# Two-layer model, state-space stage: batches projected during the gather, chunk rotation two steps sooner, B and C on GpSimd

**Profile.** How to read it: one execution, slowest core, us unless ns; L and a number is a source line. 1 busy time by engine, 2 the same in 40 slices (tenths; PEclk the granted TensorE clock), 3 DMA queues, 4 the chain that set the end, 5 groups by cost and what they waited for, 6 DMA issues and landing times. The chain is left out here.

```text
span 711.3 us, 14472 instructions
## 1 busy us (share of the span) xinstructions
PE 521.8 (73%) x4826; PEld 380.1 (53%) x4826; DVE 413.3 (58%) x1177; ACT 285.9 (40%) x740; POOL 288.9 (41%) x390
## 2 busy tenths in 40 slices
PE   5477888687879899999500498999889689996000
PEld 3233444344454799999400364455556589996000
DVE  6598676283237566666255466564746446665247
ACT  4315565265825055555400355131222156664000
POOL 6205555174820354442166527254112424440663
PEclk9855899699978799999855699695998689999555
DMA  4840415440024022222211260000002013231222
GB/s 107 91 90 14 83 23 70 138 137 3 2 77 117 19 55 59 61 61 50 56 48 48 57 236 0 1 0 1 1 1 60 26 34 68 68 64 41 49 61 70
DMA packets 42563, 39.98 MB, mean 56 GB/s; under 512 B 9292, under 2 KB 34844, under 8 KB 42492
## 3 DMA queue, kind: packets, MB, share of 16 engines
q1 hardware_dynamic: 34844, 27.49, 15.7%
q0 software_dynamic: 5248, 10.40, 7.5%
q10 hardware_dynamic: 2400, 1.18, 0.6%
HBM read 23.94 MB, written 8.56 MB: 46 GB/s over the span
## 5 line engine op out<-in xcount | busy, mean ns | idle before, releaser
L1240 POOL DMA_INDIRECT xin<-token_rows,token x82 | 78.6, 959 | 133.3 <-PE banks L925 46.4
L934 PE MATMUL banks<-xTt,W1s 128*128 128x128 f32 x828 | 107.4, 278 | 0.0
L934 PEld LDWEIGHTS banks<-xTt,W1s 128*128 128x128 f32 x828 | 100.5, 194 | 0.0
L678 ACT ACTIVATE PT<-banks 128x1024 f32<-128x1024 f32 (+1 forms) x80 | 67.3, 851 | 34.0 <-PE banks L499 33.1
L597 DVE TENSOR_REDUCE mx<-banks 128x4 f32<-128x768 f32 x64 | 59.2, 950 | 19.1 <-PE banks L472 18.8
L737 POOL TENSOR_SCALAR_AFFINE_SELECT PT<-PT 128x512 f32<-128x512 f32 (+1 forms) x64 | 40.5, 632 | 55.5 <-ACT PT L678 55.4
L1160 DVE COPY W1s<-W1x 128x774 f32 (+1 forms) x82 | 41.2, 502 | 31.1 <-issue 15.0
L734 POOL TENSOR_SCALAR_AFFINE_SELECT PT<-PT 128x512 f32<-128x512 f32 (+1 forms) x64 | 40.4, 633 | 40.1 <-ACT PT L678 39.3
L1051 ACT ACTIVATE act_sb<-banks,W1s 128x128 f32<-128x128 f32 x156 | 44.6, 368 | 24.7 <-PE banks L934 17.8
L1169 DVE SCALAR_TENSOR_TENSOR act_sb<-banks,W1s,gate 128x128 f32<-128x128 f32 x129 | 37.3, 345 | 25.7 <-ACT gate L1051 24.9
L519 PE MATMUL banks<-PT,Vext 128*9 128x128 f32 x1024 | 44.7, 316 | 0.0
(11 more groups left out here) (335 smaller groups left out, 1057.5 us busy)
## 6 DMA issues: line engine op xcount, KB each, us to landing
W1x<-in_L_ffn_We SPq DMA_DIRECT2D x12, 384.0 KB
expert_rows<-y_sb SPq DMA_DIRECT2D x43, 64.0 KB
qrep<-W1x SPq DMA_DIRECT2D x42, 64.0 KB
krep<-W1x SPq DMA_DIRECT2D x42, 64.0 KB
expert_rows<-y_sb SPq DMA_DIRECT2D x39, 65.0 KB
token_rows<-X SPq DMA_DIRECT2D x8, 256.0 KB, 2.4
W1x<-in_L_ffn_w SPq DMA_DIRECT2D x1, 2048.0 KB
qrep<-m SPq DMA_DIRECT2D x96, 2.0 KB
```

The costliest lines, as they stand in the source:

```text
L678: exped(nc.scalar.activation(m["PT"][0:keys, n % 3, 4 * quad:4 * quad + 4, c0:c1].rearrange("p (o g) c -> p o g c", o=2), pair_of_banks((" ...
L934: last = nc.tensor.matmul(out[:, c * P:(c + 1) * P], lhsT=m["W1s"][:, t % DEPTH, k * P:(k + 1) * P], rhs=m["xTt"][:, t % DEPTH, :], start= ...
L1240: nc.gpsimd.indirect_dma_start(out=m["xin"][:, t % slots_n, :], out_offset=None, in_=m["x_dram"][layer][:, :], in_offset=bass.IndirectOffs ...
```

**Starting point.**

| | us |
|---|---|
| median of 3 runs | 712.55 |
| lowest, highest | 710.47, 737.73 |
| profiled execution | 713.05 |
| its span | 711.3 |
| TensorE, VectorE busy in the span | 521.8, 413.3 |
| ScalarE, GpSimd busy | 285.9, 288.9 |

**Task.**

```
proj = u @ W_in                  # z (256), x (256), Bp (64), Cp (64), dt (4), A (4), trap (4), angles (32)
Bp, Cp = layernorm(Bp) * g + b, layernorm(Cp) * g + b
DT = softplus(dd_dt + dt_bias)
phase = cumsum(angles * mean(DT))
Bp_rot, Cp_rot = rope_pairs(Bp, phase), rope_pairs(Cp, phase)
decay = exp(min(-softplus(dd_A), -1e-4) * DT)
inp = (trap * Bx + (1 - trap) * Bx_prev) * DT      # Bx = outer(x, Bp_rot)
h = decay * h + inp;  y = h . Cp_rot               # over the 512 tokens of a sequence
out = ((y + D * x) * silu(z)) @ W_out
```

**Modification.** Nothing of the arithmetic changes, only which engine does a piece and when.
- TensorE no longer waits for the gathers. It does transposes, columns, gates and inputs batch by batch as each is normalised. ScalarE follows, with a table load for Sqrt and one for Silu around each batch's root. `half_pi` is set at the start.
- The copies of `PJx` are all on ScalarE, as are those of `ACn`, `FE` and `nE`. The moments of batches 0 to 2 are taken by VectorE during the gather.
- The unit root is taken per batch, and GpSimd multiplies by it (`unit_variance`), scales and shifts every chunk, chunk 0 too, and makes `gam` and `gD`. In the scan these passes lie at the first, second and fourth step of a chunk.
- A rotation has two parts, issued at the second and third step of a chunk and before gating.

The diff, cut (also left out: the bodies of gain, shift and dots, which are those of `scale_and_shift` one by one, the removed `first_chunk`, and the bodies of `gates(b)` and `inputs(b)`, which now use two banks per batch and wait for the copies of the batch before):

```diff
-fill_count, made_count = 5, 9
+fill_count, made_count = 6, 9
 ORDER = [b * TPB + c for c in range(TPB) for b in range(BATCH)]
-Z_BANKS = (5, 7, 5, 7, 5, 7, 0, 1)
-X_BANKS = ((5, 7, 0, 1), (2, 3, 5, 7))
+Z_BANKS = (5, 7)
+X_BANKS = ((4, 6), (4, 6), (4, 6), (2, 3))
...
+            filled(g.memset(m["half_pi"][:, :], math.pi / 2))
...
-            quiet(g.memset(m["half_pi"][:, :], math.pi / 2))
-            pool.wait_ge(filled.sem, 1)
+            pool.wait_ge(filled.sem, 2)
             pool.wait_ge(spread.sem, BATCH)
...
+            def unit_root(b):
+                pool.wait_ge(v_in.sem, b + 1)
+                var = m["var"][:, of_batch(b), :]
+                v_pow(g.tensor_tensor(var, var, m["minus_half"][:, :].rearrange("p (t k) -> p t k", t=TPB), ALU.pow))
...
+            for b in range(BATCH):
+                unit_root(b)
+            def unit_variance(c):
+                tiles = of_chunk(c)
+                affine(g.tensor_tensor(BC[:, tiles, :, :], PJs[:, tiles, 0:2 * NS].rearrange("p t (k n) -> p t k n", k=2),
+                                       m["var"][:, tiles, :].unsqueeze(3).to_broadcast([P, BATCH, 2, NS]), ALU.mult))
...
             pool.wait_ge(rest, 16 * 7)
-            pool.wait_ge(lo_sb.sem, BATCH)
+            pool.wait_ge(v_pow.sem, BATCH)
+            unit_variance(0)
+            gain(0)
+            shift(0)
+            dots(0)
+            pool.wait_ge(e_sb.sem, 1)
+            coefs(g.tensor_tensor(m["gam"][:, :, :], m["ea"][:, :, :], m["ca"][:, :, :], ALU.mult))
+            pool.wait_ge(coefs.sem, 1)
+            coefs(g.tensor_tensor(m["gam"][:, :, :], m["gam"][:, :, :], m["ACn"][:, :, NH:2 * NH], ALU.add))
             pool.wait_ge(coefs.sem, 2)
+            pool.wait_ge(e_sb.sem, 3)
+            coefs(g.tensor_tensor(m["gD"][:, :, :], m["gam"][:, :, :], m["eD"][:, :, :], ALU.mult))
+            pool.wait_ge(coefs.sem, 3)
+            pool.wait_ge(in_sb.sem, 2 * BATCH)
             for i in range(TILES):
+                c, b = divmod(i, BATCH)
...
                 scaled(i, "xab", "gam", xab)
-                if i % BATCH == 0:
-                    pool.wait_ge(skipped.sem, i // BATCH + 1)
+                if i == 0:
+                    unit_variance(1)
+                if b == 0:
+                    pool.wait_ge(skipped.sem, c + 1)
                 scaled(i, "xs", "skip", xs)
-                if i % BATCH == 0 and i // BATCH + 1 < TPB:
-                    scale_and_shift(i // BATCH + 1)
-                if i == BATCH:
-                    pool.wait_ge(hi_sb.sem, 2)
-                    pool.wait_ge(hi_last.sem, 2)
+                if b == 0 and c + 1 < TPB:
+                    gain(c + 1)
+                if b == 1 and c + 1 < TPB:
+                    shift(c + 1)
+                    dots(c + 1)
+                if b == BATCH - 1 and c + 2 < TPB:
+                    unit_variance(c + 2)
...
-            pe.wait_ge(quiet.sem, 1)
             pe.wait_ge(win, 16)
             pe.wait_ge(centred.sem, 1)
...
+            for b in range(BATCH - 1):
+                transposes(b)
+                pe.wait_ge(x_sb.sem, b + 1)
+                columns(2 * b)
+                columns(2 * b + 1)
+                gates(b)
+                inputs(b)
+            pe.wait_ge(x_sb.sem, BATCH - 2)
+            spin(6, (BATCH - 1) % 2)
+            transposes(BATCH - 1)
             pe.wait_ge(last_sb.sem, 1)
...
+            columns(TILES // 2 - 2)
+            columns(TILES // 2 - 1)
+            gates(BATCH - 1)
             pe.wait_ge(last_sb.sem, 3)
-            for b in range(2):
-                inputs(b, 1)
-            spin(6, 4)
+            inputs(BATCH - 1)
             pe.wait_ge(made.sem, made_count)
             pe.wait_ge(ac.sem, 1)
...
             pe.wait_ge(sh_sb.sem, 1)
-            pe.wait_ge(lo_sb.sem, BATCH)
...
-            gates(2)
-            pe.wait_ge(e_sb.sem, 3)
-            gates(3)
+            pe.wait_ge(F_sb.sem, 2)
             pe.wait_ge(parts.sem, 1)
...
             pT_ps(last)
-            pe.wait_ge(z_sb.sem, 6)
-            for b in range(2, BATCH):
-                inputs(b, 1)
-            pe.wait_ge(z_sb.sem, 8)
-            pe.wait_ge(hi_last.sem, 2)
+            pe.wait_ge(in_sb.sem, 2 * BATCH)
+            pe.wait_ge(e_sb.sem, 3)
             pe.wait_ge(pT_sb.sem, 1)
             decays(0)
-            spin(10, 0)
+            spin(14, 0)
             turned(0)
             products(0)
-            pe.wait_ge(hi_sb.sem, 2)
+            pe.wait_ge(z_sb.sem, 2 * BATCH)
...
             gexp(s.activation(m["gexp"][:, :], m["gap"][:, :], ACT.Exp, scale=1.0 / 1.5))
             s.preload_act_table(ACT.Sqrt)
+            roots(0)
             for b in range(BATCH - 1):
...
+                s.preload_act_table(ACT.Silu)
+                x_copy(b)
+                columns(2 * b)
+                columns(2 * b + 1)
+                squares(b)
+                gates(b)
+                if b + 1 < BATCH - 1:
+                    s.preload_act_table(ACT.Sqrt)
+                    roots(b + 1)
+                inputs(b)
             s.preload_act_table_set("natural_log_exp_and_others")
+            squares(BATCH - 1)
             act.wait_ge(s_in.sem, 1)
...
-            for b in range(BATCH):
-                act.wait_ge(in_ps.sem, b + 1)
-                lo_sb(inputs(b, 0))
+            inputs(BATCH - 1)
+            act.wait_ge(sh_ps.sem, 1)
+            sh_sb(s.copy(m["ACn"][:, :, :], bank(6)[:, 0:TILES * 8].rearrange("p (t c) -> p t c", c=8)))
             act.wait_ge(sh_sb.sem, 1)
             e_sb(s.activation(m["ea"][:, :, :], m["ACn"][:, :, 0:NH], ACT.Exp))
+            act.wait_ge(cum_ps.sem, 2)
+            F_sb(s.copy(m["FE"][:, 0, :, :], bank(6)[:, 192:256].rearrange("p (t h) -> p t h", h=NH)))
+            F_sb(s.mul(m["nE"][:, :, :], bank(6)[:, 128:192].rearrange("p (t h) -> p t h", h=NH), -1.0))
             act.wait_ge(F_sb.sem, 1)
             eF_sb(s.activation(m["FE"][:, 1, :, :], m["FE"][:, 0, :, :], ACT.Exp))
             act.wait_ge(cum_ps.sem, 4)
...
             s.preload_act_table(ACT.Silu)
-            gates(2)
-            gates(3)
+            gates(BATCH - 1)
             act.wait_ge(pT_ps.sem, 1)
...
-            act.wait_ge(quiet.sem, 1)
+            act.wait_ge(filled.sem, 2)
             act.wait_ge(turn.sem, 1)
             trig(s.activation(m["ang"][:, 0, :], m["ang"][:, 2, :], ACT.Sin, scale=-TURN))
             act.wait_ge(angle.sem, 1)
...
             s.preload_act_table(ACT.Exp)
-            for b in range(2, BATCH):
-                act.wait_ge(in_ps.sem, BATCH + b + 1)
-                hi_sb(inputs(b, 1))
...
                 if part == 0:
-                    if c:
-                        dve.wait_ge(affine.sem, 2 * c)
+                    dve.wait_ge(affine.sem, 3 * c + 3)
+                    dve.wait_ge(trig.sem, 1)
+                    link(v.tensor_tensor(tmp, od, sin, ALU.mult))
+                    link(v.tensor_tensor(d1, ev, sin, ALU.mult))
+                    dve.wait_ge(trig.sem, 2)
                     link(v.tensor_tensor(d0, ev, cos, ALU.mult))
-                    link(v.tensor_tensor(tmp, od, sin, ALU.mult))
-                elif part == 1:
+                else:
                     link(v.tensor_tensor(d0, d0, tmp, ALU.subtract))
-                    link(v.tensor_tensor(d1, ev, sin, ALU.mult))
-                else:
                     link(v.tensor_tensor(tmp, od, cos, ALU.mult))
                     rotated(v.tensor_tensor(d1, d1, tmp, ALU.add))
...
                 if c == 0 and b >= 1:
                     normalise(b - 1)
+                if c == 0 and b >= 2:
+                    moments(b - 2)
...
+            moments(BATCH - 2)
             normalise(BATCH - 1)
...
-            for b in range(BATCH - 1):
-                moments(b)
+            moments(BATCH - 1)
...
-            dve.wait_ge(sh_ps.sem, 1)
-            sh_sb(v.tensor_copy(m["ACn"][:, :, :], bank(6)[:, 0:TILES * 8].rearrange("p (t c) -> p t c", c=8)))
-            moments(BATCH - 1)
-            dve.wait_ge(cum_ps.sem, 2)
-            F_sb(v.tensor_copy(m["FE"][:, 0, :, :], bank(6)[:, 192:256].rearrange("p (t h) -> p t h", h=NH)))
...
-            dve.wait_ge(e_sb.sem, 3)
-            for b in range(2):
-                dve.wait_ge(in_ps.sem, BATCH + b + 1)
-                hi_last(inputs(b, 1))
-            first_chunk()
-            dve.wait_ge(trig.sem, 2)
-            for part in range(3):
-                rotate(0, part)
-            unit_variance(1)
+            rotate(0, 0)
+            rotate(0, 1)
+            skips(0)
...
-            skips(0)
             weights(0)
             for i in range(TILES):
                 c, b = divmod(i, BATCH)
-                if b == BATCH - 1 and c + 1 < TPB:
-                    rotate(c + 1, 2)
                 if i >= 2:
                     stats(i - 2)
                 if i < STATES:
...
                     weights(i + 1)
                     if i + 1 >= BATCH:
```

(8 more changed lines are left out.)

116 lines of the change are left out of this document (30 added, 86 removed).

**Effect.** Faster: a run takes 4.2% less time than it did.

| us | before | changed |
|---|---|---|
| median (7 runs each, same chip) | 712.55 | 681.51 |
| lowest, highest | 707.41, 737.73 | 678.35, 691.47 |
| profiled execution, its span | 713.05, 711.3 | 691.47, 689.8 |

The changed kernel is faster: ratio 0.958, 95% interval [0.9532, 0.9627]. The forecast was 685. The ratios leave out executions more than 1.5% above the fastest of their kernel, so a ratio can differ from that of the medians beside it.

What follows compares the result with a forecast made beforehand. Bounds taken: TensorE's wait for the gather, VectorE's chain to the scan, then TensorE in the scan, with rotation waits and low clock. Sum 6.9+5.6-2.3+18 = 28.2 off 713.05 gives 685 us; forecast's own range 680 to 693, all runs 677 to 704.

Steps and rivals of the forecast that it cites:

- signs of being wrong: Scan low stretch over 10 us, rotation products 1 us or more, roots over 2 us late, xae after rotation's last product.
- Part 1: Gather: batches projected as they arrive, so batch 3's transposes start 6.9 us sooner; bounds 2.3 and 7.3.
- that rival: Gather: TensorE's and ScalarE's work stretches it, 3 us if each gather takes 0.1 longer, giving 688; counted within forecast's 0.79.
- the roots were to be at most 1 us late: Gather: ScalarE's square roots come on time or under 1 us late, despite four more table loads.
- Part 2: Batch 3's transposes to first state product: 5.6 us saved, less 2.3 for engines side by side and a low clock.
- the 1.7 us there: Batch 3's transposes to angle: earlier exp/ln table load, two reductions and gam products off VectorE's chain save 1.7 us.
- the term for VectorE beside GpSimd: Ahead of the scan: about 11 VectorE operations beside GpSimd work cost 0 to 3.3 us, within the 2.3 taken.
- Part 3: Scan: 6.4 us of waits go and the higher clock saves 13, less 1.4 in the first chunk: 18 us.
- The 1.4 us set aside: Scan, first chunk: VectorE with the rotation is as long as TensorE, so 1.4 us is given back.
- The clock comes up late: Rival: batches and chain run low, two of three low scan stretches return; 702 us, chance 0.10.
- The scan never leaves the low level: Rival: TensorE enters the scan low and full work doesn't lift the clock; 742 us, chance 0.05.
- The rotation was not the last: Rival: something else holds the same scan step, waits of about 1.5 us and low stretches stay; 701, chance 0.06.

Runs made afterwards that it cites:

- both edits: Kernel before, without TensorE's wait for the end of the gather and with the next chunk's rotation ahead of gating: 698.12 us, ratio 0.9717.
- The first experiment: Kernel before with one edit, TensorE's wait for the end of the gather removed: 724.42 us (702.96 to 731.37), no ratio given.
- second and third experiments: Second: kernel before with only the next chunk's rotation early, 698.59 us, ratio 0.9745. Third: changed kernel with the rotation put back late, 700.93 us, ratio 0.978.

**Why the prediction was right, point by point.**

The time and the mechanisms of the three parts were right; the sizes agree more closely than was earned. The stages of the first profile sum to 29.9 us less, against the 28.2 forecast, but those of the two later profiles of the same kernel to 23.5 and 23.3 less. Two of the four things that the prediction named as signs of being wrong also came: a rotation product of over 1 us (1.15) and a square root over 2 us behind its spread (2.3).

**Part 1 (6.9 us forecast, 7.1 measured).** Right in size and in its steps: batch 2 begins low and ends high, the fillers end as batch 3 comes. The gather isn't stretched: its 32 issues take 46.3 us before and 46.2 now, so that rival falls. One step was too kind: the roots were to be at most 1 us late, and batch 1's is 390.16-387.84 = 2.3 behind its spread, because gates and a table load stand before it; VectorE caught up before batch 3. The table load costs its 1.28 and no drain: the activation behind it starts 0.02 later, as in the earlier trace rows. So the 1380 ns of the Trainium skill (ScalarE: Activation LUTs, What ACT_TABLE_LOAD costs) is not seen here. What the forecast didn't have is that ScalarE can stall for 1 to 4 us while it works in the gather. Where it did, T3 came at 57.8 to 59.1 and the 7 us shrank to about 1 or 2 (six of the twelve profiles with early projection, among them two of the three of the unedited changed kernel). That the first profile had no such stall is luck.

**Part 2 (5.6 less 2.3 forecast, 2.6 measured; 4.2 in the two later profiles of the same kernel).** By pieces: the angle is done 15.55 behind T3 instead of 15.58, so the 1.7 us there were eaten up; from there to the end of the rotation 3.0 us were saved, of 3.9; and 0.4 was lost behind it, where the fillers ran partly low. The mechanism was right, the term for VectorE beside GpSimd was mis-sized. I took about 1.5 us from the one row of 0.98 in the earlier trace rows, and wrote that the trace has one such pair. It has more. In the kernel before, xae took 1.11 where it takes 0.61 by itself, and the first rotation product beside xab 0.72 instead of 0.43:

```profile
429.78 1.11 POOL L1507 TENSOR_TENSOR xae<-PJx,gD 128x256 f32<-128x256 f32 x1
```

```profile
431.47 0.72 DVE L1889 TENSOR_TENSOR BCt<-BC,ang 128x256 f32<-128x256 f32 x1
```

Measured: the four split passes 4.0 instead of 1.4, the two first rotation products 1.95 instead of 0.86, the angle 0.84 instead of 0.69; 2.6+1.1+0.15 = 3.8 us (about 2.6 in the later profiles). The Trainium skill (SBUF — State Buffer, Who interferes with whom) says that a VectorE operation with two SBUF inputs and a GpSimd operation that reads SBUF exclude each other for a whole instruction, and so do copies and casts in modes that use both ports. The prediction's estimate by it was some 4 us, and this trace agrees: 3.8. That the casts here run in such a mode no run shows, but one took 1.15 instead of 0.27. The experiment that moved GpSimd away shows the cause for the split. The forecast's hint that it would show in the rotation products at 1 us and more was half of it: most was lost at the split, which I hadn't named as a place. That the split then held up TensorE by 2.02 and the fillers covered the rotation was not foreseen. Nor was it that GpSimd's last unit root waits for its masks and the other three roots: it ends 8.5 behind T3, where the prediction had 6.7.

**Part 3 (18 us forecast, 20.2 measured).** Right, and in its terms: TensorE's idle time in the scan fell from 7.4 to 0.7 us (6.4 forecast) and its busy time from 86.4 to 72.9 (13 forecast). No wait for BCt or xae is left, the clock is 1.00 over the whole scan, and a full step is 465.77-460.72 = 5.05 as before with the clock up. The 1.4 us set aside for a longer VectorE in the first chunk wasn't used. In the seven other profiles of the changed kernel and its versions with early rotation and fillers, the scan takes 76.4 to 76.6, at a mean clock of 0.96: there the fillers end earlier, a wait of 1.0 us for the rotation (2.3 where GpSimd was held back) stands ahead of the scan, and its first part runs at the low level. With the state product then at 19.4 to 20.0 behind T3, chain and scan together are 96 us against 94.6 in the first profile. The one without fillers took 86.1. So the clock of 1.00 over the whole scan is also partly luck.

What the prediction left out is that not every such wait is followed by a low stretch. The last of the four waits of the kernel before isn't, the clock is 1.00 in the 5 us around it and 0.99 from 496 to 530:

```profile
507.46 0.41 PE L1578 MATMUL banks<-ident,BCt 128*64 128x128 f32 x2 [1.58 <-DVE BCt L1896]
```

In the scans of this and three other profiles (the early projection alone, the rotation late, both edits) eleven waits of 1.1 to 1.7 us begin with the clock up; eight are followed by a low stretch and three are not. What decides it is open.

**The rivals.** "The clock comes up late" was right about batch 2 and about fillers at the low level, not about the scan. "The scan never leaves the low level" didn't happen in the changed kernel, and no profile shows a scan that is low throughout. The first experiment has the longest scan, 110.68 us, but TensorE entered it with the clock at 1.00 (435 to 440) and was low from the wait for xae on, so it isn't this rival either. "The rotation was not the last" fell by the second and third experiments. What the early projection alone is worth in time is not shown: with the rotation moved it added 0.3%, within the noise. Nor was the move of B and C to GpSimd run by itself: what separates the kernel before with both edits (0.9717) from the changed kernel (0.952 to 0.966) is known by the lengths of the stages only, a chain of 19.4 to 21.1 instead of 23.7 and a scan of 73.6 to 76.4 instead of 88.1.

**What to carry to other kernels.**

A TensorE-bound loop whose clock falls pays for a short wait several times over: here a few waits of 1.6 us and the low stretches behind most of them were 12.9 us of scan in one profile and 20.2 in another. So look for the waits inside such a loop first; the early projection, outside of it, could not be told from noise by itself, neither with these waits nor without them. Moving elementwise passes to GpSimd isn't free for VectorE while both read SBUF: as an estimate, count each VectorE instruction beside them as ending when GpSimd's does. And judge fillers by the loop behind them as well, not only by the time that they take.

**What the runs showed that was not expected.**

- Fillers may be worth more than the wait they cover: 14 of them, 3.2 us, against a scan 86.1 instead of 76.4 us long in the one profile without them.
- Where the clock is low, full work doesn't lift it soon: after the first wait in the first experiment TensorE was busy 11.85 of 12 us and the clock stayed at 0.50, 0.50 and 0.58 over three stretches of 12 us; without fillers it stayed low for about 30 us. What decides how long is open.
- Stalls of ScalarE marked remote, 0.7 to 3.8 us each, while it copies and gates during the gather; none in the kernel before, where it is idle then. Without square roots and their table loads in the gather there were none in two profiles; but there were none either with the masks in the gather, where the loads remain, nor in the first profile of the unedited kernel, and there were two of 1.3 and 2.3 in the kernel before with the early projection alone and one of 3.0 in the kernel before with both edits, whose only table load near it ended 5.6 us earlier (391.61; the stall began at 397.2). So the table loads are not shown as the cause. It stays open, and so does the reason why these stalls delay T3 in some profiles only.
- Time largely follows the mean granted clock of the whole execution: the kernel before took 705.24 at 0.826 and 728.97 at 0.782. A good part of every spread here is that, and profiles of one kernel differ by it in stages that no edit touches.
